# Three tiles in flight in the routed mixture: TensorE's turn reordered, and the gates' transposes in two bank sets

## The diff under test

TensorE's loop turn goes from output(i), rows_in(i+3), hidden(i+2), turn_hidden(i+1) to hidden(i+2), turn_hidden(i+1), output(i), rows_in(i+3). ScalarE's relu then runs one tile ahead in its loop (its first one is taken out in front of it), and VectorE takes `keep` of tile i+2 before `finish` of tile i. The prologue of TensorE, which already ended with turn_hidden(0), is as it was. In the gates, the transposes of a chunk go to one of two sets of three PSUM banks, and TensorE issues them up to two chunks ahead of the logits instead of one. Logits and ranks move to banks 6 and 7 for it; both parts' ranks now share a bank.

```diff
-        pst, psx, psd, psh, pso = ps[:, 0:3, :], ...
-        psg = [ps[0:P, 3 + i, 0:CT * NEXP] for i in range(2)]
-        psr = [ps[0:P, 5 + a, 0:2 * NEXP] for a in range(len(PARTS))]
+        pst, psx, psd, psh, pso = [ps[:, 0:3, :], ps[:, 3:6, :]], ...
+        psg = [ps[0:P, 6 + i, 0:CT * NEXP] for i in range(2)]
+        psr = ps[0:P, 7, 0:2 * NEXP]
...
                 turn_in(0)
+                turn_in(1)
                 for a, (lo, hi) in enumerate(PARTS):
                     for c in range(lo // CT, hi // CT):
                         logits(c)
-                        if c + 1 < hi // CT:
-                            turn_in(c + 1)
+                        if c + 2 < hi // CT:
+                            turn_in(c + 2)
                     ranks(a)
-                    if hi < NT:
-                        turn_in(hi // CT)
+                    for c in range(hi // CT, min(hi // CT + 2, CHUNKS)):
+                        turn_in(c)
...
                     for c in range(UNROLL):
+                        hidden((c + 2) % UNROLL, e[c + 2])
+                        turn_hidden((c + 1) % UNROLL)
                         output(c, e[c])
                         rows_in((c + 3) % UNROLL)
-                        hidden((c + 2) % UNROLL, e[c + 2])
-                        turn_hidden((c + 1) % UNROLL)
...
+                relu(0, expert_of_tiles(nc, expert, 0, 1, mybir.EngineType.Activation)[0])
                 with act.Fori(0, XT // UNROLL - 1) as it:
-                    e = expert_of_tiles(nc, expert, it * UNROLL, UNROLL, mybir.EngineType.Activation)
+                    e = expert_of_tiles(nc, expert, it * UNROLL + 1, UNROLL, mybir.EngineType.Activation)
                     for c in range(UNROLL):
-                        relu(c, e[c])
+                        relu((c + 1) % UNROLL, e[c])
                         rows_T((c + 3) % UNROLL)
...
                     for s in range(UNROLL):
+                        keep((s + 2) % UNROLL)
                         finish(s, e[s])
-                        keep((s + 2) % UNROLL)
```

More of the change, by code:

```diff
@@ L1853, in routed @@
         ps = loc.enter_context(nc.psum_tensor("ro_ps", [128, 8, 512], F32))
-        pst, psx, psd, psh, pso = ps[:, 0:3, :], ps[:, 0:2, 0:2 * L], ps[:, 2:4, :], ps[:, 4:6, :], ps[:, 6:8, 0:D]
-        psg = [ps[0:P, 3 + i, 0:CT * NEXP] for i in range(2)]
-        psr = [ps[0:P, 5 + a, 0:2 * NEXP] for a in range(len(PARTS))]
+        pst, psx, psd, psh, pso = [ps[:, 0:3, :], ps[:, 3:6, :]], ps[:, 0:2, 0:2 * L], ps[:, 2:4, :], ps[:, 4:6, :], ps[:, 6:8, 0:D]
+        psg = [ps[0:P, 6 + i, 0:CT * NEXP] for i in range(2)]
+        psr = ps[0:P, 7, 0:2 * NEXP]
         (s_w, s_iota, s_link, s_plink, s_var, s_std, s_h, s_t, s_hT, s_g, s_gap, s_exp, s_count, s_rank, s_pos, s_table) = (sem(n) for n in (
@@ L1946, in turn_in @@
                     pe.sem_inc(s_h, -1)
-                    turn(nc, h[:, c * CT:(c + 1) * CT, :], S.ident, pst).then_inc(s_t, 1)
+                    turn(nc, h[:, c * CT:(c + 1) * CT, :], S.ident, pst[c % 2]).then_inc(s_t, 1)
                 def logits(c):
@@ L1960, in ranks @@
                     pe.sem_inc(s_count, -1)
-                    nc.tensor.matmul(psr[a][:, 0:NEXP], earlier[0:P, 0:P], counts[:, :], start=True, stop=True)
-                    nc.tensor.matmul(psr[a][:, NEXP:2 * NEXP], S.ones[0:P, 0:P], counts[:, :], start=True, stop=True).then_inc(s_rank, 1)
+                    nc.tensor.matmul(psr[:, 0:NEXP], earlier[0:P, 0:P], counts[:, :], start=True, stop=True)
+                    nc.tensor.matmul(psr[:, NEXP:2 * NEXP], S.ones[0:P, 0:P], counts[:, :], start=True, stop=True).then_inc(s_rank, 1)
                 pe.wait_ge(s_w, 16 * 5)
@@ L2019, in _ @@
                     for c in range(UNROLL):
+                        hidden((c + 2) % UNROLL, e[c + 2])
+                        turn_hidden((c + 1) % UNROLL)
                         output(c, e[c])
                         rows_in((c + 3) % UNROLL)
-                        hidden((c + 2) % UNROLL, e[c + 2])
-                        turn_hidden((c + 1) % UNROLL)
                 e = expert_of_tiles(nc, expert, XT - UNROLL, UNROLL, mybir.EngineType.PE)
+                hidden(2, e[2])
+                turn_hidden(1)
                 output(0, e[0])
                 rows_in(3)
-                hidden(2, e[2])
-                turn_hidden(1)
-                output(1, e[1])
                 hidden(3, e[3])
                 turn_hidden(2)
+                output(1, e[1])
+                turn_hidden(3)
                 output(2, e[2])
-                turn_hidden(3)
                 output(3, e[3])
@@ L2040, in turned_in @@
                     act.sem_inc(s_t, -1)
-                    turned(nc, pst, hT[c % 2]).then_inc(s_hT, 1)
+                    turned(nc, pst[c % 2], hT[c % 2]).then_inc(s_hT, 1)
                 def rows_T(s):
@@ L2068, in _ @@
                     rows_T(s)
+                relu(0, expert_of_tiles(nc, expert, 0, 1, mybir.EngineType.Activation)[0])
                 with act.Fori(0, XT // UNROLL - 1) as it:
-                    e = expert_of_tiles(nc, expert, it * UNROLL, UNROLL, mybir.EngineType.Activation)
+                    e = expert_of_tiles(nc, expert, it * UNROLL + 1, UNROLL, mybir.EngineType.Activation)
                     for c in range(UNROLL):
-                        relu(c, e[c])
+                        relu((c + 1) % UNROLL, e[c])
                         rows_T((c + 3) % UNROLL)
-                e = expert_of_tiles(nc, expert, XT - UNROLL, UNROLL, mybir.EngineType.Activation)
-                relu(0, e[0])
+                e = expert_of_tiles(nc, expert, XT - UNROLL + 1, UNROLL - 1, mybir.EngineType.Activation)
+                relu(1, e[0])
                 rows_T(3)
-                for s in range(1, UNROLL):
-                    relu(s, e[s])
+                relu(2, e[1])
+                relu(3, e[2])
             @block.vector
@@ L2121, in place @@
                     dve.wait_ge(s_rank, a + 1)
-                    link(TS(ntile[:, :], psr[a][:, NEXP:2 * NEXP], 0.5 / L, 0.5 - 0.5 / L, ALU.mult, ALU.add))
+                    link(TS(ntile[:, :], psr[:, NEXP:2 * NEXP], 0.5 / L, 0.5 - 0.5 / L, ALU.mult, ALU.add))
                     link(TS(ntile[:, :], ntile[:, :], MAGIC, MAGIC, ALU.add, ALU.subtract))
@@ L2127, in place @@
                     link(STT(out=adj[:, :], in0=adj[:, :], scalar=2.0 * L, in1=prev[:, :], op0=ALU.mult, op1=ALU.subtract))
-                    link(TT(adj[:, :], adj[:, :], psr[a][:, 0:NEXP], ALU.add))
+                    link(TT(adj[:, :], adj[:, :], psr[:, 0:NEXP], ALU.add))
                     link(TT(run[a][:, :, :], run[a][:, :, :], bc(adj[:, :], 2 * (hi - lo), 2), ALU.add))
@@ L2189, in _ @@
                     for s in range(UNROLL):
+                        keep((s + 2) % UNROLL)
                         finish(s, e[s])
-                        keep((s + 2) % UNROLL)
                 e = expert_of_tiles(nc, expert, XT - UNROLL, UNROLL, mybir.EngineType.DVE)
                 for s in range(UNROLL):
-                    finish(s, e[s])
                     if s < 2:
                         keep(s + 2)
+                    finish(s, e[s])
                 for s in range(UNROLL):
```

## The computation

```python
gate_logits = x_flat @ Wg + bg + bias                      # 3125 x 8
topk_vals, topk_idx = jax.lax.top_k(gate_logits, 2)
topk_w = jax.nn.softmax(topk_vals, axis=-1)
combine = (one_hot(topk_idx, 8) * topk_w[..., None]).sum(axis=1)
h = relu(einsum('td,edh->teh', x_flat, W1) + b1)           # 256 -> 512
y = einsum('teh,ehd->ted', h, W2) + b2                     # 512 -> 256
out = einsum('ted,te->td', y, combine)                     # added to x
```

## Where the time went without the edit

| what | value |
|---|---|
| median of 3 runs | 3614.26 us (3613.08 to 3615.16) |
| the profiled execution's own time | 3619.42 us |
| its span | 3617.6 us |
| PE busy over the whole span | 2649.8 us (73%) |
| 3280 to 3380 us, inside the loop of tiles: PE busy, DVE busy, ACT busy | 71.42, 18.28, 24.64 us of 100 |
| granted TensorE clock there | 1.00 |
| 3100 to 3140 us, gates: PE busy, granted clock | 18.49 us of 40, 0.50 |
| first and last output product (weight loads of line 2005) | 3180.8 and 3569.2 us |

### One profiled run, no edit

One profiled execution on the slowest core, in us unless ns is written; L12 is line 12 of the kernel. 1 busy time (PEld: TensorE's weight loads), 2 busy tenths in 40 slices (PEclk: granted clock), 3 DMA queues, 4 the chain that ended last, 5 costly groups with the idle time before them and its releaser, 6 DMA issues. The chain is left out here.

```text
span 3617.6 us, 48401 instructions
## 1 busy us (share of the span) xinstructions
PE 2649.8 (73%) x10993; PEld 1916.9 (53%) x10994; DVE 1936.2 (54%) x5267; ACT 1329.5 (37%) x4140; POOL 1496.2 (41%) x1367
## 2 busy tenths in 40 slices
PE   0587777267676664589999956999999998367773
PEld 0443333055555543467777744777777776344442
DVE  9333223199999983322222134888888887411113
ACT  0221111055555541133333323666666665122221
POOL 4057777677777750000000004555555553420032
PEclk9888888689989986689999967999999999599997
DMA  3023333356666652040000015434444442121122
GB/s 134 36 92 115 115 114 115 114 173 182 183 181 179 179 132 70 1 93 1 0 0 0 0 41 199 113 109 113 113 112 113 112 113 72 54 70 43 50 77 81
DMA packets 183363, 343.43 MB, mean 95 GB/s; under 512 B 37948, under 2 KB 128560, under 8 KB 182055
## 3 DMA queue, kind: packets, MB, share of 16 engines
q0 software_dynamic: 79408, 220.16, 21.4%
q1 hardware_dynamic: 103909, 122.74, 10.5%
HBM read 246.99 MB, written 95.69 MB: 95 GB/s over the span
## 5 line engine op out<-in xcount | busy, mean ns | idle before, releaser
L1582 POOL DMA_INDIRECT e_got<-table,e_take x416 | 462.1, 1111 | 1038.4 <-POOLq L1580 939.5
L782 POOL DMA_INDIRECT e_x<-table,e_rec x416 | 488.2, 1173 | 142.3 <-issue 113.0
L609 POOL DMA_INDIRECT edge_records<-pm_rec,pm_put x392 | 377.0, 962 | 235.4 <-POOLq L607 119.5
L800 PE MATMUL e_pss<-e_msg_a,e_same 128*125 128x256 f32 x832 | 283.8, 426 | 253.2 <-PEq L797 253.1
L800 PEld LDWEIGHTS e_pss<-e_msg_a,e_same 128*125 128x125 f32 x832 | 165.1, 209 | 317.5 <-issue 292.6
L819 ACT ACTIVATE e_prod<-e_x,e_rec 128x64 f32<-128x64 f32 x1248 | 308.9, 333 | 0.0
L647 PE MATMUL pm_psw<-pm_M,pm_r 128*128 128x512 f32 x392 | 232.8, 725 | 97.3 <-PEq L644 96.3
L1259 ACT ACTIVATE m_hid<-m_psh,m_bn 128x375 f32<-128x375 f32 x320 | 178.6, 608 | 324.4 <-ACTq L1254 324.4
L1193 DVE SCALAR_TENSOR_TENSOR x_nodes<-m_pso,m_weights,x_nodes 125x256 f32 (+1 forms) x200 | 82.1, 477 | 377.2 <-DVEq L1189 377.2
L801 PE MATMUL e_pss<-e_msg_b,e_same 128*125 128x256 f32 x832 | 274.2, 414 | 0.0
L1597 PE MATMUL e_pss<-e_msg,e_same 128*125 128x256 f32 x832 | 256.3, 390 | 3.6 <-PEq L1594 3.6
(11 more groups left out here) (353 smaller groups left out, 5203.6 us busy)
## 6 DMA issues: line engine op xcount, KB each, us to landing
e_rec<-edge_records SPq DMA_DIRECT2D x104, 536.0 KB, 4.4
mw<-in_fW SPq DMA_DIRECT2D x16, 512.0 KB, 10.4
ro_rows<-rows_by_expert SPq DMA_DIRECT2D x64, 128.0 KB, 2.0
out_by_expert<-ro_y SPq DMA_DIRECT2D x64, 128.0 KB, 1.7
e_x<-table,e_rec POOLq DMA_INDIRECT x416
e_got<-table,e_take POOLq DMA_INDIRECT x416
rows_by_expert<-sums SPq DMA_DIRECT2D x4, 1600.0 KB, 21.9
edge_records<-pm_rec,pm_put POOLq DMA_INDIRECT x392, 2.4
```

Source lines behind the costliest of these rows:

```text
L609: pool.indirect_dma_start(S.rec, bass.IndirectOffsetOnAxis(put[e.slot][:, j:j + 1], 0), rec[e.slot][:, j, :], None).then_inc(out[e.slot], 16)
L782: pool.indirect_dma_start(x[e.slot][:, j, :], None, S.table1, bass.IndirectOffsetOnAxis(idx[:, j, D:D + 1], 0)).then_inc(x_in[e.slot], 16)
L800: nc.tensor.matmul(to, same[s][:, j, :], ma[s][:, j, C:C + D], start=True, stop=False)
L1582: pool.indirect_dma_start(got[e.slot][:, j, C:C + T2], None, S.table2, bass.IndirectOffsetOnAxis(take[e.slot][:, j:j + 1], 0)).then_inc(go ...
```

## A guess before measuring

TensorE was taken to pace the loop, standing still once a turn for the ReLU. 3614.3 us - 54 (shorter turns) + 5 (given back) - 2 (gates) = 3563 us, range 3551 to 3578.

## Timing with the edit

The edit saved 1.5% of the run time.

| | before | changed |
|---|---|---|
| median | 3614.71 us (4 runs) | 3558.57 us (3557.33 to 3562.45, 4 runs) |
| ratio | | 0.9847, 95% interval 0.983 to 0.9864 |
| profiled execution, its span | 3619.42, 3617.6 us | 3557.33, 3555.6 us |
| 3280 to 3380 us: PE busy, granted clock | 71.42 us, 1.00 | 82.91 us, 1.00 |
| median turn of the loop | 6.15 us | 5.29 us |

What follows compares the result with a forecast made beforehand.

Steps and rivals of the forecast that it cites:

- What set the turn: TensorE's loop: a 6.15 us turn has one 1.79 us wait for ReLU before the output product, which the change removes.
- The size of the new wait: Loop, rows_in to hidden of the same tile, through ScalarE's copy: TensorE would wait 0.93 us per turn.
- three legs of the old trace: Loop: 0.12 us from rows_in's end to the copy, 0.37 for the copy, 0.44 from ScalarE's end to TensorE's start.
- The 5 us given back: Loop: some 5 us lost to expert-number reads at every fourth turn's head and to semaphores between turn_hidden and output.
- the loads should still arrive in time: Loop: loads, landing two microseconds after the store of four tiles earlier, should still be in time.
- The drain: End of the kernel: the forecast said only that the tail after the loop stays, with no separate gain.
- The gain of 0.86 us per turn: Loop: a turn falls from 6.15 to 5.29 us; over 63 turns that is 54 us.
- The gates: Gates ahead of the loop, part 0 on the path to the first loads: 2 us gained.
- the weighing of the first logits: Gates, part 0: first logits stand behind the second chunk's transposes, set against perhaps 3 us saved; net 2 us gained.
- the third chunk's wait: Gates, part 0: VectorE waits 6.01 us for the third chunk's logits; earlier transposes and copy take off perhaps 3 us.
- Part 1 of the routing: Gates: part 1 gets later, but in the shadow of the scatters; no size given.

## Looking back

### Why the prediction was right

- **What set the turn was right, and it is the main cause.** TensorE's loop stood still once per tile, 1.79 us, for the ReLU between the hidden transposes and the output product of one tile. The change puts a turn between the two and leaves a wait of 0.93 us for the copy of the turned rows. Turns fell from 6.15 to 5.29 us, and 61 of them from 374.55 to 325.28 us: 49.3 of the 56.1 us. With the loop's order changed alone the kernel took 3559.55 us, against 3614.6 before in the same series of runs, and 3558.57 with the whole change. One more ReLU instruction per tile made 61 turns of the kernel before 42.5 us longer (the kernel took 3657.86 us), and those of the changed one 0.4 us.
- **The size of the new wait was right.** The wait for the copy was put together from three legs of the old trace as 0.93 us, and measured at 0.93, with each leg as forecast (0.12 us to the copy's start, 0.37 for the copy, 0.44 to TensorE's start). One more copy per tile made the turn 0.28 us longer and the kernel 3574.2 us; moving the rows' transposes ahead of the output product, with the loads ahead of the stores, made the turn 4.47 us and the kernel 3509.6 us.
- **The 5 us given back were put down to the wrong thing, and were too many.** They were meant for reading the expert numbers at the head of every fourth turn, and for semaphores. Heads cost next to nothing: all turns but a few last 5.29 to 5.34 us. What the loop gave back was 3.2 us of the 61 * 0.86 = 52.5, some 2.3 us of it in longer turns; the rest is rounding, and a turn before that was 6.14 us in the mean where 6.15 was taken. Most of the longer turns, up to 6.35 us, waited for rows while GpSimd gathered the results of part 0 (3388.7 to 3432.4). The loads took 2.0 us from issue to landing ahead of that stretch and 3.0 to 4.0 us in it. One was issued at 3424.28 and landed 3.96 us later, and its transposes began 0.10 us after that, at 3428.35. The forecast had said that the loads should still arrive in time; outside this stretch they did, most of them 1.1 to 1.5 us ahead of their transposes (1.9 to 2.4 us in the kernel before), in it five did not, and neither did the last load of all, at the end of the loop (a turn of 5.77 us). With the loads issued ahead of the stores they took up to 3.8 us under the same gathers and still landed at least 1.3 us early, and no turn was longer than 4.50 us. That kernel changed TensorE's order as well, so what the earlier loads alone are worth was not measured.
- **The drain was left out.** The gain of 0.86 us per turn was counted for 63 turns. The last two tiles need no more rows, and in the changed kernel their output products wait for nothing. Before, each of them waited for its ReLU (1.92 and 1.78 us), the last product started 11.1 us after the third last, and the granted clock was 0.58 from 3563 to 3571 us; now it starts 4.2 us after it, at 1.00. From the third last output product to the end the changed kernel takes 8.3 us less, where the count had 1.7. With the loop's order changed alone the 4.2 us are there as well, with the gates changed alone it is 11.7 us.
- **The gates had the wrong sign.** A gain of 2 us was forecast; the stretch from the first normed chunk to the first scatter grew from 41.45 to 43.57 us. The step that failed is the weighing of the first logits, held back by the second chunk's transposes, against the third chunk's wait. The last wait did fall by 3.9 us, but both of the others grew by 3 us, since the second logits were caught in the same way behind the third chunk's transposes. The kernel with the gates changed alone took 3617.19 us, ratio to before 1.0004 (0.9995 to 1.0014), with the same 43.56 us in the trace. Part 1 of the routing had been forecast to get later; its last logits came 12.6 us after the first scatter instead of 19.5. That gained nothing: from the first scatter to the first output product it took 61.6 us, against 61.8.

The forecast time was 4.4 us too high. For the whole loop it had 54 - 5 = 49 us of gain, and the trace has 49.3 + 8.3 + 0.2 = 57.8 us, 9 more: some 7 of them from the drain and 2 because turns gave back 3 us and not 5. For the gates it had 2 us of gain, and the trace has 2.1 us of loss, 4 less. Together that is some 5 us. That the total came so near is luck in part, as the two misses have opposite signs.

### What to carry to other kernels

Where an in-order engine hands a tile to another engine and takes it back, put the work of another tile between, and then look for the handoff that has become adjacent by it: its price can be read from the legs of the old trace, and here it could be hidden too, with one more move in the order. An in-order queue also holds ready work behind work that isn't ready: a step issued earlier helps only if its input is there by then, as the gates show. Count fill and drain of a pipeline by themselves, since they have fewer waits and may run at another clock.

### What the runs showed of the hardware that was not expected

- A quarter of a microsecond can cost the clock. With TensorE idle for 1.79 us in turns of 6.14 us the granted clock was 1.00 in the loop; with 2.05 us of idle time in turns of 6.4 us it was 0.93 on average, and 16 turns of 61 lasted 8.08 us: in one of them the output product's eight matmuls took 3.67 us instead of 1.97, at 0.56. One added instruction of 0.25 us made the kernel 43.2 us slower (3657.86 us), some 27 us of them by the clock. With waits of 0.93 and of 1.21 us the clock stayed at 1.00. No run lies between 1.79 and 2.05 us.
- A second ScalarE instruction right behind another one adds less than its own duration: the step from one copy to the next was 0.26 us, though they lasted 0.37 and 0.38 us, and a turn grew by 0.28.
- A load of 128 KB took 2.0 us from issue to landing, and 3.0 to 4.0 us while GpSimd's gathers were running (2.9 to 3.8 us in the kernel before).
- Stages that were not touched began the mixture between 3071.25 and 3080.89 us in the profiles of this study, so that differences of a few microseconds between two kernels had to be read inside the stage.
